# Twenty extra matmuls at the start of two passes, and a gate update cut in thirds, in a four-layer graph network

### What does this kernel compute?

```python
x = _layernorm(x + _L0_gnn_ref(x, edge_index, edge_weight1, ...))   # GRU update
x = _layernorm(x + _L1_gnn_ref(x, edge_index_t, ...))               # two linear maps, sums over neighbours
x = _layernorm(x + _L2_gnn_ref(x, edge_index, ...))                 # relu messages, mean, relu update
x = _layernorm(x + _L3_gnn_ref(x, edge_attr_64, ...))               # gelu messages, sum, gelu update

# the update of the first layer
gi = aggr @ W_ih.T + b_ih
gh = x @ W_hh.T + b_hh
r = sigmoid(i_r + h_r); z = sigmoid(i_z + h_z)
n = tanh(i_n + r * h_n)
return (1.0 - z) * n + z * x
```

### What was edited?

Two edits. TensorE's loop gets a wait for the previous pass's additions and 20 bf16 matmuls of 65x128 against 65x512 ahead of its first step in passes 3 and 4; they write PSUM bank 0, which the first real chunk overwrites. And in pass 1 VectorE's three operations of the gate update (minus x, times z, plus 2x; each 128x768) become nine of 128x256, spread between the chunks' PSUM reads, with three counts a pair on the semaphores `diff_done`, `zd_done` and `y_done`. The square sums move ahead of the third chunk's reads, and the row sums, the key comparison and the centering move behind the scaling.

```diff
@@ -70,6 +70,7 @@
 WEIGHT_DMAS = 17
 BIAS_DMAS = 10
 ZERO_FIRST = 12
+WARM = 20
 
 
 class Pair:
@@ -316,11 +317,11 @@
         gate_done = event("gate_done", {1: 3})
         rn_done = event("rn_done", {1: 3})
         tanh_done = event("tanh_done", {1: 1})
-        diff_done = event("diff_done", {1: 1})
-        zd_done = event("zd_done", {1: 1})
+        diff_done = event("diff_done", {1: 3})
+        zd_done = event("zd_done", {1: 3})
         cnt_done = event("cnt_done", {3: 2})
         pre_done = event("pre_done", {3: 1, 4: 1})
-        y_done = event("y_done", {1: 1, 2: 1, 3: 3, 4: 1})
+        y_done = event("y_done", {1: 3, 2: 1, 3: 3, 4: 1})
         sum_done = event("sum_done", u14)
         cen_done = event("cen_done", u14)
         sq_done = event("sq_done", u14)
@@ -675,6 +676,11 @@
                     t = pe.transpose(pT[:, c, i * P:(i + 1) * P], rows[b.q][:, at:at + P], ident[:, :])
                 t.then_inc(t_done.sem, 1)
 
+            def keep_warm(c, n):
+
+                for _ in range(n):
+                    pe.matmul(pG[:, c, :], ones65[:, :], bias_of("gru"), start=True, stop=True)
+
             def update_chunk(ph, b, k):
 
                 pe.wait_ge(t_copied.sem, t_copied.at(ph, b, k))
@@ -777,6 +783,9 @@
 
             for ph in range(1, 4):
                 def body(s, ph=ph, f=NORM_SKEW[ph]):
+                    if first(s) and ph == 3:
+                        pe.wait_ge(dst_added, 32 * PAIRS * 3)
+                        keep_warm(0, WARM)
                     if first(s):
                         transpose_chunk(ph, s, 0)
                         transpose_chunk(ph, s, 1)
@@ -801,6 +810,8 @@
 
             def body4(s):
                 if first(s):
+                    pe.wait_ge(dst_added, 32 * PAIRS * 4)
+                    keep_warm(0, WARM)
                     transpose_chunk(4, s, 0)
                 update_chunk(4, s, 0)
                 if (s + 1).real:
@@ -847,7 +858,7 @@
 
                 act.wait_ge(g_done.sem, g_done.at(1, b, k))
                 if (b - 2).real:
-                    act.wait_ge(zd_done.sem, zd_done.at(1, b - 2))
+                    act.wait_ge(zd_done.sem, zd_done.at(1, b - 2, 2))
                 c = bank(1, b, k)
                 act.activation(groups(gates[b.p], k * CH, CH, 2 * D),
                                pG[:, c:c + 2, :].rearrange("p a (g c) -> p (a g) c", c=256)[:, :, 0:2 * D],
@@ -856,7 +867,7 @@
             def tanh(b):
                 act.wait_ge(g_used.sem, g_used.at(1, b, 2))
                 if (b - 2).real:
-                    act.wait_ge(diff_done.sem, diff_done.at(1, b - 2))
+                    act.wait_ge(diff_done.sem, diff_done.at(1, b - 2, 2))
                 act.activation(act_n[b.p][:, :], pre_n[b.p][:, :], ACT.Tanh).then_inc(tanh_done.sem, 1)
 
             def deviation(b):
@@ -1172,6 +1183,29 @@
                     for k in range(first, last):
                         newton_step(ph, b, k)
 
+            def minus_x(b, k):
+
+                if k == 0:
+                    dve.wait_ge(tanh_done.sem, tanh_done.at(1, b))
+                    dve.wait_ge(in_rows.sem(b), in_rows.at(1, b))
+                dve.tensor_tensor(groups(diff[b.p], k * CH, CH), groups(act_n[b.p], k * CH, CH), x_of(1, b, k * CH, CH),
+                                  ALU.subtract).then_inc(diff_done.sem, 1)
+
+            def times_z(b, k):
+
+                dve.wait_ge(diff_done.sem, diff_done.at(1, b, k))
+                v = groups(diff[b.p], k * CH, CH)
+                dve.tensor_tensor(v, groups(gates[b.p], k * CH, CH, 2 * D)[:, :, D:2 * D], v, ALU.mult
+                                  ).then_inc(zd_done.sem, 1)
+
+            def plus_2x(b, k):
+
+                dve.wait_ge(zd_done.sem, zd_done.at(1, b, k))
+                if k == 0:
+                    y_free(1, b)
+                dve.scalar_tensor_tensor(groups(y[b.q], k * CH, CH), x_of(1, b, k * CH, CH), 2.0,
+                                         groups(diff[b.p], k * CH, CH), ALU.mult, ALU.add).then_inc(y_done.sem, 1)
+
             def body1(s):
                 h, f, m = s - 1, s - 2, s - 4
                 if s.real:
@@ -1182,47 +1216,46 @@
                 newton_steps(1, m, 1, 2)
                 if s.real:
                     plus_n(s, 0)
+                if h.real:
+                    minus_x(h, 0)
                 newton_steps(1, m, 2, 3)
                 if s.real:
                     plus_n(s, 1)
+                if h.real:
+                    minus_x(h, 1)
                 newton_steps(1, m, 3, 4)
+                if f.real:
+                    square_sums(1, f)
                 if h.real:
-                    dve.wait_ge(tanh_done.sem, tanh_done.at(1, h))
-                    dve.wait_ge(in_rows.sem(h), in_rows.at(1, h))
-                    dve.tensor_tensor(groups(diff[h.p], 0, G), groups(act_n[h.p], 0, G), x_of(1, h, 0, G), ALU.subtract
-                                      ).then_inc(diff_done.sem, 1)
+                    minus_x(h, 2)
                 newton_steps(1, m, 4, 5)
                 if h.real:
-
-                    dve.wait_ge(diff_done.sem, diff_done.at(1, h))
-                    dve.tensor_tensor(groups(diff[h.p], 0, G), groups(gates[h.p], 0, G, 2 * D)[:, :, D:2 * D],
-                                      groups(diff[h.p], 0, G), ALU.mult).then_inc(zd_done.sem, 1)
+                    times_z(h, 0)
                 newton_steps(1, m, 5, 6)
                 if h.real:
-
-                    dve.wait_ge(zd_done.sem, zd_done.at(1, h))
-                    y_free(1, h)
-                    dve.scalar_tensor_tensor(groups(y[h.q], 0, G), x_of(1, h, 0, G), 2.0, groups(diff[h.p], 0, G), ALU.mult, ALU.add
-                                             ).then_inc(y_done.sem, 1)
+                    times_z(h, 1)
                 newton_steps(1, m, 6, 7)
                 if s.real:
                     times_r(s, 2)
+                if h.real:
+                    times_z(h, 2)
                 newton_steps(1, m, 7, 8)
                 if s.real:
                     plus_n(s, 2)
+                if h.real:
+                    plus_2x(h, 0)
                 newton_steps(1, m, 8, 9)
-                if f.real:
-                    square_sums(1, f)
-                newton_steps(1, m, 9, 10)
                 if h.real:
+                    plus_2x(h, 1)
+                newton_steps(1, m, 9, 12)
+                scale(1, m)
+                if h.real:
+                    plus_2x(h, 2)
                     row_sums(1, h)
-                newton_steps(1, m, 10, 11)
                 if (s - 5).real:
                     build_same(1, s - 5)
-                newton_steps(1, m, 11, 12)
                 if h.real:
                     center(1, h)
-                scale(1, m)
 
             steps(dve, body1, 5)
 
```

### What did one profiled run look like?

The page is one execution under the profiler, slowest core; times in us unless marked ns, Lnnn a source line. Parts: engine busy times, 40 slices in busy tenths (PEclk is TensorE's granted clock), DMA queues, the critical chain, the costliest instruction groups (busy, mean ns, idle before and its releaser), DMA issues. The chain is left out here.

```text
span 4326.9 us, 74708 instructions
## 1 busy us (share of the span) xinstructions
PE 3090.7 (71%) x16758; PEld 2516.5 (58%) x16758; DVE 2909.4 (67%) x7208; ACT 1626.3 (38%) x4024; POOL 2986.1 (69%) x2361
## 2 busy tenths in 40 slices
PE   2666666568888888878866666666659998885554
PEld 1444444356666666666655555555558997774443
DVE  3444444347777777767757666666658679996998
ACT  0111111134444444444433232222224334444998
POOL 6777777757878888878877777777757558872000
PEclk9999999999999999999977777776767559996887
DMA  9455554456666666666658787777757568874665
GB/s 343 126 129 133 132 135 118 116 96 140 132 134 137 141 140 134 135 130 136 136 109 270 215 226 212 221 220 222 210 121 170 123 138 185 186 171 127 215 217 179
DMA packets 887069, 709.69 MB, mean 164 GB/s; under 512 B 607177, under 2 KB 683182, under 8 KB 886978
## 3 DMA queue, kind: packets, MB, share of 16 engines
q1 hardware_dynamic: 694870, 592.56, 45.6%
q0 software_dynamic: 185024, 90.27, 17.9%
q10 hardware_dynamic: 7084, 25.91, 1.5%
HBM read 406.14 MB, written 302.27 MB: 164 GB/s over the span
## 5 line engine op out<-in xcount | busy, mean ns | idle before, releaser
L595 POOL DMA_INDIRECT sums<-summed,s_rows x784 | 1273.2, 1624 | 456.1 <-issue 274.7
L562 POOL DMA_INDIRECT rows<-sums,g_rows x980 | 993.9, 1014 | 313.5 <-issue 280.4
L675 PE MATMUL pT<-ident,rows 128*128 128x128 f32 x3136 | 604.9, 312 | 239.8 <-DMA rows<-sums,g_rows 143.0
L844 ACT COPY xt<-pT 128x512 f32<-128x512 f32 (+1 forms) x980 | 487.0, 497 | 428.9 <-PE pT L675 419.3
L693 PE MATMUL pG<-w_gru,xt 128*128 128x256 f32 x2352 | 642.9, 397 | 0.0
L675 PEld LDWEIGHTS pT<-ident,rows 128*128 128x128 f32 x3136 | 443.5, 174 | 283.0 <-DMA rows<-sums,g_rows 169.1
L693 PEld LDWEIGHTS pG<-w_gru,xt 128*128 128x128 f32 x2352 | 473.2, 201 | 100.2 <-issue 9.3
L1048 DVE TENSOR_TENSOR same<-keyr,pD 128x512 f32<-128x512 int32 (+1 forms) x392 | 214.5, 547 | 455.9 <-PE pG L764 445.2
L698 PE MATMUL pG<-bias,ones 65*128 65x256 bf16 (+2 forms) x686 | 235.5, 343 | 373.7 <-ACT xt L844 367.4
L562 POOL DMA_INDIRECT rows<-x,g_rows x392 | 380.7, 971 | 120.8 <-issue 101.8
L700 PE MATMUL pG<-w_u,xt 128*128 128x64 f32 (+1 forms) x2744 | 436.8, 309 | 0.0
(11 more groups left out here) (129 smaller groups left out, 6230.5 us busy)
## 6 DMA issues: line engine op xcount, KB each, us to landing
x_nodes<-xn SPq DMA_DIRECT2D x294, 256.0 KB
rows<-x_nodes SPq DMA_DIRECT2D x294, 256.0 KB
keyr<-key_rows SPq DMA_DIRECT2D x196, 256.0 KB
sums<-zeros SPq DMA_DIRECT2D x98, 512.0 KB, 4.2
rows<-sums SPq DMA_DIRECT2D x196, 256.0 KB
rows<-sums SPq DMA_DIRECT2D x98, 512.0 KB
sums<-zeros SPq DMA_DIRECT2D x98, 260.0 KB, 3.8
rows<-sums SPq DMA_DIRECT2D x98, 260.0 KB
```

What stands on the lines that cost most here:

```text
L562: pool.indirect_dma_start(to[:, 0, :], None, src, bass.IndirectOffsetOnAxis(g_rows[:, b.c, col:col + 1], 0)).then_inc(done.sem(b), 16)
L595: pool.indirect_dma_start(dst, bass.IndirectOffsetOnAxis(s_rows[:, b.c, col:col + 1], 0), summed[b.q][:, at:at + n], None, compute_op=ALU. ...
L675: t = pe.transpose(pT[:, c, i * P:(i + 1) * P], rows[b.q][:, at:at + P], ident[:, :])
L844: act.copy(xt[c][:, 0:n], pT[:, c, 0:n]).then_inc(t_copied.sem, 1)
```

### How fast was the old version?

| what | value |
|---|---|
| median of three runs | 4481.4 us |
| the runs | 4304.64, 4481.4, 4544.09 us |
| the profiled execution | 4328.66 us, span 4326.9 us |
| TensorE busy in the span | 3090.7 us (71%) |
| VectorE busy | 2909.4 us (67%) |
| GpSimd busy | 2986.1 us (69%) |
| ScalarE busy | 1626.3 us (38%) |
| mean granted TensorE clock | 0.866 |

### Did it help?

Slower: a run takes 3.9% more time than it did.

| | before | after |
|---|---|---|
| median | 4393.02 us (4 runs) | 4469.02 us (4 runs) |
| the runs | 4298.81, 4304.64, 4481.4, 4544.09 | 4444.03, 4450.11, 4487.93, 4493.73 |
| ratio | | 1.0389, 95% interval 1.0265 to 1.0513: slower |
| the profiled execution | 4328.66 us | 4487.93 us |
| mean granted TensorE clock in it | 0.866 | 0.807 |

The ratio compares with those runs of the kernel before that lie near its fastest (4298.81 and 4304.64), so it leaves out the kernel's own spread; the medians are 1.7% apart. The runs of the kernel before that later went with the experiments make 48 in all: 4254.82 to 4544.09 us, median 4439.3. Against that median the changed kernel's is 0.7% longer. The spread is the subject of this case, not a nuisance beside it.

What follows compares the result with a forecast made beforehand. It took the fourth pass to be bound by TensorE at the low clock and VectorE at the high, the second by GpSimd; 4250 us staying high plus 70 us for a later low stretch gave 4320 us, range 4240 to 4490.

Steps and rivals of the forecast that it cites:

- The two regimes and their price: Fourth pass: TensorE sets the pace at 1.2 GHz, VectorE at 2.4; low-clock time runs at 0.68 of the high pace.
- They remove the low start, and a pass that never rises: Fourth pass: the 20 matmuls, at most 8.5 us, prevent a low start and an always-low pass, not a later fall.
- A typical later low stretch of 70 us: Fourth pass: a loss of 70 us to a later stretch at the low clock, added to 4250 us.
- the strongest way to miss: Fourth pass: the clock falls within the first tens of us and stays low for most of it, about 4480 us.
- The last pass, under 5 us: Last pass: ScalarE is busy 45.32 of 50 us even at mean clock 0.78, so a warmed start gains under 5 us.
- The second pass, 0 within 10 us: Second pass: GpSimd's indirect DMAs fill the time, so splitting VectorE's gate operations changes 0, within 10 us either way.

### Why was the prediction wrong?

The cause of the measured time is the fourth pass at the low clock. In the profiled execution of the changed kernel TensorE's granted clock was at 1.2 GHz for all but 24 us of that pass's 941, against some 300 of 746 us before; the pass grew by 195.6 us, the passes up to it shrank by 39.5, the last grew by 3.2, and that is the whole 159.3 us between the two spans. The pass's length goes by its low-clock time: in the seven traces whose fourth pass has no more than twenty matmuls ahead of it and none inside, it took 683 to 941 us with 116 to 918 us of it low, and less 0.32 us for each low us that is 646 to 650 us in all seven. Over the 44 runs of the kernel before that were made beside the experiments, time and mean granted clock have a correlation of -0.99.

- **The two regimes and their price: right.** The prediction had the fourth pass run at 247/362 of the high pace when the clock is low, 4250 us if it stays high and 4550 if never. The fastest of 48 runs of the kernel before took 4254.82 us, the slowest 4544.09. With the gate update cut in thirds, one run with the pass high but for 116 us took 4222.53.
- **"They remove the low start, and a pass that never rises": the failing step.** It took the 20 bf16 matmuls for something that warms TensorE, and the start for what decides the pass. Neither holds. All twenty ran at the low clock (8.71 us); with sixty in their place they took 25.78 us, at a granted clock of 0.50 to the last. The clock rose only once the pass's own fp32 work had begun: within some 3 us of it in four of five traces with twenty (18 us in the fifth), against 9 to 54 us in the four with one matmul or none. If the matmuls are what brought that rise forward, they saved some of the low start, by estimate 2 to 16 us at 0.32 us for each us. And no traced pass was one that never rose: the clock rose in all eleven, with or without added matmuls, and in all eleven it fell again within about 170 us of the pass's beginning. With thirty fp32 matmuls over the full array the clock was truly high 10 us before the first rows, and the times were those of a kernel without them, median 4429.8 against 4454.4 us for the kernel before on that chip.
- **"A typical later low stretch of 70 us": the term that made the sum wrong.** The forecast added 70 us to the 4250 us of a pass that stays high. In the profiled run of the changed kernel the stretch after the fall at 3189 us lasted to the end of the pass, 904 us, worth 904 x 0.32 = 289 us. I took the stretch of one profiled run (240 us low, 77 us lost) for typical, though the three times before said otherwise: 4481.4 and 4544.09 us lie 231 and 294 us over that 4250. With the passes up to the fourth 39.5 us shorter the base is about 4210, and the changed kernel's four runs lie 234 to 284 us over it. The prediction named this as the strongest way to miss ("the clock falls again within the first tens of us", "stays low for most of the pass", about 4480 us), and that is what happened, at 4469.
- **The last pass, under 5 us: not contradicted, nor settled.** It took 393.1 us against 389.9. The twenty held its first transposes back: they began 4 us later than in the traces without matmuls there (10.1 to 10.3 us after the last indirect addition, against 6.0 to 6.2). But the pass took 379 to 408 us over the eleven traces, and spread by more than these 3 us with the matmuls and without, so what the matmuls change in its length isn't shown.
- **The second pass, 0 within 10 us: missed.** It fell from 1357.6 to 1321.5 us, 36 of the 39.5 us gained ahead of the fourth pass. The limit was named rightly (GpSimd), but its instructions and the idle time before each were taken as fixed. Both became shorter when VectorE's three operations of 0.95 us became nine of 0.42: 1737 to 1677 ns for one kind of addition (the other stayed at 1601), 1053 to 1022 ns for the gathers (1039 in the second trace without thirds), 0.331 to 0.305 us idle. All nine traced kernels with the gate update in thirds took 1318 to 1322 us for this pass, the two without 1358 and 1352 us, so that this gain belongs to that edit is shown; no run took the thirds and the sums moved with them apart. Why is argued only: the Trainium skill, "SBUF — State Buffer", section "SBUF: two separate sides", says that VectorE and GpSimd share a port pair, which a VectorE instruction with two SBUF inputs holds for its whole length against a GpSimd instruction that reads SBUF. The traces agree in direction (the longest addition fell from 2362 to 2154 ns); no run isolated it.

What sustains the loss is also seen in the traces. At the high clock VectorE sets the pace (48 of 50 us), so TensorE has holes, and the lasting falls stand behind such holes: 1.34 of 2.5 us worked in the changed kernel, 1.58 in the kernel before, 1.44 with the matmuls alone. The kernel before, ahead of its fall at 3310 us and behind it:

```profile
3307.50:3310.00 2.50, 1.58 (x13) 1.47 (x14) 2.50 (x5) 0.59 (x1) 2.00 (x2) 1.00 1.01 238
3310.00:3312.50 2.50, 2.50 (x14) 2.27 (x14) 2.46 (x8) 1.75 (x4) 1.45 (x2) 0.50 0.63 96
```

At the low clock TensorE is full at 50.00 of 50, so a low stretch leaves no such holes, and yet the clock doesn't come back for 50 us in one run, 240 in another, 610 in a third, or to the end. What ends a low stretch was not found. Nor is it settled why a pass that stays low (an estimated 770 us or more of it) is more frequent with the twenty bf16 matmuls: 15 of 16 runs against 31 of 78 of the kernels without exactly them, 11 against 24 if the line is drawn 15 us higher. With one matmul in their place three of six runs stayed low and with sixty two of six, and a high clock at the start is not the reason. That tendency is measured; its mechanism stays open.

The Trainium skill, "TensorE: Matmul & The Clock Gate", section "Why this matters for your kernels", advises warming TensorE with matmuls before measuring. The fp32 ones here agree; the sixty bf16 ones over 65 rows, clock 0.50 for 25.8 us, don't, and the measurement decides. The same table has idle gaps between bursts bring the clock down. The falls here agree in direction only: TensorE had thinned out to 1.34 of 2.5 us ahead of the changed kernel's, with work in every such stretch.

### What carries over to other kernels?

A kernel whose runs differ by 5% may have two regimes rather than noise: read the granted clock by pass, price each regime from its own stretch, and forecast how often each comes, from all the times there are and not from the one that was profiled. Before adding matmuls to warm TensorE, see in a trace that this kind raises the clock at all, and that the pass would hold it: here VectorE sets the pace at the high clock, and in all eleven traces a fall came anyway. Small gains (here 36 us of the second pass) are then measured by the passes of a trace, since a run's total can't show them.

### What did the runs show of the hardware?

- bf16 matmuls of 65x128 against 65x512 (all ones against 65 bias rows, 62 of them zero), back to back for 25.78 us, left the granted clock at 0.50; fp32 matmuls of 128x128 against 128x256 brought it to 1.00 in under 5 us.
- TensorE can be busy in stretch after stretch, with fp32 matmuls of 64 to 128 columns and their weight loads, at a granted clock of 0.50 that doesn't rise: 764 of 764 us in the run with the matmuls alone, 868 of 870 us in the changed kernel.
- A low stretch cost 0.32 us for each of its us, whichever kernel it fell in: the fourth pass less that was 646 to 650 us in seven traces, with 116 to 918 us low.
- Of GpSimd's indirect DMA instructions the gathers took 31 ns less each (17 ns less than in the second trace without the cut), one kind of addition 60 ns less and the other nothing less, when VectorE's operations beside them were cut from 0.95 to 0.42 us, though VectorE's busy time in the stretch rose from 834 to 908 us.
